# Attention scores from stacked high and low query parts, and one of four searches summed as signs on ScalarE

**Trace summary.** One profiled execution on the slowest core, in us unless ns is written; L12 is line 12 of the kernel. 1 busy time (PEld: TensorE's weight loads), 2 busy tenths in 40 slices (PEclk: granted clock), 3 DMA queues, 4 the chain that ended last, 5 costly groups with the idle time before them and its releaser, 6 DMA issues.

```text
span 829.1 us, 16341 instructions
## 1 busy us (share of the span) xinstructions
PE 716.3 (86%) x5986; PEld 642.1 (77%) x5986; DVE 530.6 (64%) x1210; ACT 295.6 (36%) x396; POOL 282.9 (34%) x288
## 2 busy tenths in 40 slices
PE   3525686999989949998998999999893999999996
PEld 2424585798989849898897899888782888888886
DVE  3826666866866885884885794893399444444442
ACT  1301121242542434343443253344441344444442
POOL 2501423344733822834644554534480000000000
PEclk9755566579978978996996998999996999999999
DMA  4851141142161035135134015113020122222211
GB/s 172 163 127 38 51 87 40 44 104 67 46 147 53 25 102 115 31 103 113 32 100 109 10 77 131 36 66 109 34 77 19 58 78 76 76 76 76 76 38 38
DMA packets 128850, 62.61 MB, mean 76 GB/s; under 512 B 101664, under 2 KB 119072, under 8 KB 128800
## 3 DMA queue, kind: packets, MB, share of 16 engines
q1 hardware_dynamic: 128800, 61.94, 27.9%
HBM read 34.51 MB, written 23.09 MB: 69 GB/s over the span
## 4 chain that ended last, share of the span: by engine, by line
PE 68%; DVE 14%; SPq 6%; issue 4%; DMA 4%; POOL 2%; ACT 1%; DVEq 0%; ACTq 0%; POOLq 0%
PE ps_l L343 7%; PE ps_y L343 7%; PE ps_y L344 6%; PE ps_y L345 6%; PE ps_l L345 6%; PE ps_l L344 6%; PE ps_m L615 6%; PE ps_m L691 4%; PE ps_s L343 4%; PE ps_s L603 4%; PE ps_s L345 3%; PE ps_s L344 3%; DVE ind L1255 2%; DMA xa<-in_x 2%; PE ps_m L653 2%
## 5 line engine op out<-in xcount | busy, mean ns | idle before, releaser
L907 ACT ACTIVATE region_b<-ps_l,bias 128x512 f32<-128x512 f32 x128 | 88.0, 688 | 206.9 <-PE ps_l L345 203.8
L343 PE MATMUL ps_y<-w_hi,region_c_hi 128*128 128x256 f32 x512 | 148.1, 289 | 0.0
L344 PE MATMUL ps_y<-w_lo,region_c_hi 128*128 128x256 f32 x512 | 145.7, 284 | 0.0
L345 PE MATMUL ps_y<-w_hi,region_c_lo 128*128 128x256 f32 x512 | 145.6, 284 | 0.0
L1050 POOL TENSOR_TENSOR region_c_lo<-region_b,region_c_hi 128x512 fp32r<-128x512 f32 x64 | 95.3, 1500 | 109.5 <-ACT region_c_hi L910 104.9
L343 PE MATMUL ps_l<-x2s_hi,w_hi 128*128 128x512 f32 x256 | 111.9, 437 | 15.2 <-DVE x2s_lo L1112 14.8
L1255 DVE TENSOR_SCALAR ind<-key,cand 128x2048 bf16<-128x2048 uint16 x124 | 110.9, 937 | 0.1
L345 PE MATMUL ps_l<-x2s_hi,w_lo 128*128 128x512 f32 x256 | 105.7, 413 | 0.0
L344 PE MATMUL ps_l<-x2s_lo,w_hi 128*128 128x512 f32 x256 | 105.7, 413 | 0.0
L1561 DVE TENSOR_TENSOR region_c_lo<-region_b,region_c_hi 128x512 fp32r<-128x512 f32 x64 | 44.3, 692 | 95.8 <-ACT region_c_hi L910 95.8
L343 PEld LDWEIGHTS ps_y<-w_hi,region_c_hi 128*128 128x128 f32 x512 | 98.5, 192 | 3.0
(11 more groups left out here) (171 smaller groups left out, 1230.0 us busy)
## 6 DMA issues: line engine op xcount, KB each, us to landing
acc_scr<-acc SPq DMA_DIRECT2D x8, 514.0 KB, 5.0
acc<-acc_scr SPq DMA_DIRECT2D x8, 514.0 KB, 3.4
xa<-in_x SPq DMA_DIRECT2D x8, 512.0 KB, 5.6
q_scr<-qn_hi SPq DMA_DIRECT2D x16, 256.0 KB, 4.5
q_scr<-qn_lo SPq DMA_DIRECT2D x16, 256.0 KB, 4.9
qs_hi<-q_scr SPq DMA_DIRECT2D x8, 512.0 KB, 4.1
qs_lo<-q_scr SPq DMA_DIRECT2D x8, 512.0 KB, 5.1
x<-in_x SPq DMA_DIRECT2D x32, 128.0 KB, 3.4
```

The costliest lines, as they stand in the source:

```text
L343: eng.matmul(out_ap, a[0], b[0], start=first, stop=False)
L344: eng.matmul(out_ap, a[0], b[1], start=False, stop=False)
L345: return eng.matmul(out_ap, a[1], b[0], start=False, stop=last)
L907: act.activation(g[:, f % 4, :], ps_l[:, f % 2, :], ACT.Gelu_apprx_tanh, bias=bias[:, e, f:f + 1]).then_inc(s["gelu"].handle, 1)
```

**Timings so far.**

- median of 3 runs: 831.45 us (830.91 to 840.44)
- profiled execution, its own time: 830.88 us
- profiled execution, span: 829.1 us
- mean granted TensorE clock: 0.873
- TensorE matmuls busy: 716.3 us (86%)
- VectorE busy: 530.6 us (64%)
- ScalarE busy: 295.6 us (36%)
- GpSimd busy: 282.9 us (34%)
- chain that ended last: TensorE 68%, VectorE 14%

**Task.**

```python
x = x + xattn(layernorm(x), ctx, mask)
x = x + ffn(layernorm(x))

# xattn: Q, K, V are reshaped to (b, H, -1, DK) with H = 16, DK = 16
QK_T = einsum('bhqd,bhkd->bhqk', Q, K) * mask
attn = softmax(QK_T) / sqrt(DK)
out = einsum('bhqk,bhkd->bhqd', attn, V)      # then @ Wp + bp

# ffn: the perturbed weights of experts 1 to 7
s = sort(abs(w).ravel()); k = n * 0.1 / 2
tier = where(abs(w) >= s[n - k], -1, where(abs(w) <= s[k - 1], 1, 0))
w_perturbed = w + 0.8 * w * tier
probs = softmax(h @ Wr + br)                  # h: the layernorm with gamma and beta
out = probs[0] * expert0(x) + sum(probs[1:]) * expert_perturbed(x)
```

**Change tried.** The 128 contraction rows of a score matmul now hold the high parts of four heads' queries (64 rows) above the low parts of the same heads (64 rows). The keys of the four heads lie twice on these rows, and one matmul with the high keys and one with the low keys, 256 columns each, make all four products; eight heads take four such matmuls. The first batch's keys go through DRAM like the others, where they had been laid out directly. The fourth of the four large searches is no longer compared on VectorE and counted on TensorE: one ScalarE activation takes the sign of candidate minus key and sums it along the row, and VectorE makes the count of the sum. The candidates are half-integers, so that no sign is zero. The calls in the bodies of all engines stand in another order, and the third step's counts move from ahead of the first body into it. GpSimd's part of the body, which is left out below, is reordered in the same way.

```diff
-                sp.dma_start(qs[n][:].bitcast(F32),
-                             q_scr[n, b].rearrange("h d c r -> (h d) (c r)").rearrange("(m p) s -> p m s", p=P)).then_inc(q_in.handle, 16)
...
+                sp.dma_start(qs[n * HP:(n + 1) * HP].bitcast(F32),
+                             q_scr[n, b].rearrange("h d c r -> (h d) (c r)").rearrange("(m p) s -> p m s", p=HP)).then_inc(q_in.handle, 16)
+
+        def load_context(b):
             wait(sp, s_product, b - 1)
-            for h in range(0 if first else HH):
-                rows_h = slice(DK * h, DK * h + DK)
-                sp.dma_start(kbd[rows_h, :, :, h, :].rearrange("p n c k -> p (n c) k").bitcast(F32),
-                             kh_scr[b, rows_h].rearrange("p (n k) -> p n k", k=CT)).then_inc(k_in.handle, 16)
+            for n in range(2):
+                for h in range(H // QG):
+                    to = n * HP + DK * h
+                    sp.dma_start(kbd[to:to + DK, :, :, h, :].rearrange("p n m k -> p (n m) k").bitcast(F32),
+                                 kh_scr[b, DK * h:DK * h + DK].rearrange("p (n k) -> p n k", k=CT)).then_inc(k_in.handle, 16)
...
-        load_first_keys()
         for n in range(2):
-            for c in range(DC):
-                sp.dma_start(kh_scr.rearrange("b p (n c k) -> n c p b k", n=2, c=DC)[n, c],
-                             kT[n][:, c].rearrange("p (b k) -> p b k", k=CT).bitcast(F32)).then_inc(kh_out, 16)
+            for m in range(QG):
+                half_rows = slice(HP * (m % 2), HP * (m % 2) + HP)
+                sp.dma_start(kh_scr.rearrange("b p (n m k) -> n m p b k", n=2, m=QG)[n, m],
+                             kT[n][half_rows, m // 2].rearrange("p (b k) -> p b k", k=CT).bitcast(F32)).then_inc(kh_out, 16)
         sp.wait_ge(kv_biased, 2 * KC)
         sp.dma_start(v_scr.rearrange("b t d -> (b t) d").rearrange("(k p) d -> p k d", p=P), kv[:, 1]).then_inc(kv_out, 16)
         sp.wait_ge(kv_out, 32)
-        load_context(0, first=True)
+        sp.wait_ge(kh_out, 16 * 2 * QG)
+        load_context(0)
...
-            elif (j, m) in ((1, 1), (2, 0)):
-                wait(pe, x2T_ready, b - 1)
+            else:
+                if j == 2:
+                    wait(pe, x2T_ready, b - 1)
                 wait(pe, s_masked, b, DC * (j - 1) + m + 1)
-            else:
-                wait(pe, s_masked, b, DC * (j - 1) + m + 1)
-            three(pe, ps_s[:, m, :], [t[:, m, j * P:(j + 1) * P] for t in qs],
-                  [kbd[:, n, m].rearrange("p h k -> p (h k)") for n in range(2)]).then_inc(s_product.handle, 1)
+            for g in (2 * m, 2 * m + 1):
+                for n in range(2):
+                    mm = pe.matmul(ps_s[:, m, (g % 2) * D:(g % 2) * D + D], qs[:, g, j * P:(j + 1) * P],
+                                   kbd[:, n, g].rearrange("p h k -> p (h k)"), start=n == 0, stop=n == 1)
+            mm.then_inc(s_product.handle, 1)
...
-        for s in range(4):
+        for s in range(3):
             count(0, s)
         pe.wait_ge(proj_lo[3], 1)
-        pe.wait_ge(k0_lo_in, 16 * HH)
         wait(pe, q_lo, 0)
         scores(0, 0, 0)
         scores(0, 0, 1)
         total(0)
         scores(0, 1, 0)
         scores(0, 1, 1)
-        for s in range(4):
+        for s in range(3):
             count(1, s)
         scores(0, 2, 0)
         scores(0, 2, 1)
@@ -749,8 +748,6 @@
         for c in range(DC):
             mm = pe.matmul(ps_m[:, 0, 0:E], ones[:], bw[:, c, :], start=c == 0, stop=c == DC - 1)
         mm.then_inc(route_sum, 1)
-        for s in range(4):
-            count(2, s)
         pe.wait_ge(route_ready, 1)
 
         def body(i, rnd, first=False, last=False, turn=False):
@@ -783,64 +780,69 @@
                 if not last:
                     scores(i + 1, j, m)
 
-            if not turn:
-                total(k - 1)
-            else:
-                total(k)
+            p = k if turn else k - 1
...
             turn_probs(i, 0, last)
             h(0)
             if not last:
                 turn_queries_input(i + 1)
+            count(p, 0)
+            count(p, 1)
             h(1)
+            count(p, 2)
+            turn_probs(i, 1, last)
             values(i, 0)
-            c(0, 0, 1, 2, 3)
-            turn_probs(i, 1, last)
-            h(2)
-            t(0)
+            total(p)
             if not last:
                 queries(i + 1)
+            c(0, 0)
             values(i, 1)
             turn_probs(i, 2, last)
-            c(1, 0, 1, 2, 3)
+            c(0, 1)
+            h(2)
+            c(0, 2)
             turn_probs(i, 3, last)
             values(i, 2)
-            t(1)
             h(3)
+            t(0)
+            values(i, 3)
+            h(4)
+            turn_output(i)
             o(0)
-            values(i, 3)
             o(1)
-            turn_output(i)
-            h(4)
+            project(i, 0)
+            project(i, 1)
+            c(1, 0)
             h(5)
-            c(2, 0)
-            project(i)
-            c(2, 1)
-            o(2)
             s(0, 0)
-            c(2, 2)
+            c(1, 1)
             s(0, 1)
             h(6)
             s(1, 0)
-            c(2, 3)
+            c(1, 2)
+            s(1, 1)
             h(7)
-            t(2)
+            t(1)
+            o(2)
             turn_x2(i)
             o(3)
-            s(1, 1)
-            r(0, 1)
-            c(3, 0)
             s(2, 0)
-            c(3, 1)
+            c(2, 0)
+            r(0)
+            c(2, 1)
+            r(1)
+            c(2, 2)
+            s(2, 1)
+            r(2)
+            s(3, 0)
             o(4)
+            r(3)
             o(5)
-            c(3, 2)
-            s(2, 1)
-            c(3, 3)
-            s(3, 0)
-            r(2, 3)
+            t(2)
             s(3, 1)
             o(6)
             o(7)
...
+        def sum_signs(k, rnd):
+
+            wait(act, cand_step, k - 1)
+            act.activation(ind[3][:], key[:, key_of[rnd][3], :], ACT.Sign, bias=cand[:, 3:4], scale=-1.0,
+                           accum_out=signs[:]).then_inc(signs_summed.handle, 1)
...
+        act.wait_ge(state_ready, NS + 5)
+        act.wait_ge(key_ready, 6)
+        sum_signs(0, 0)
         probs(0, 0)
+        sum_signs(1, 0)
         probs(0, 1)
+        sum_signs(2, 0)
 
         def body(i, rnd, first=False, last=False, turn=False):
             def more_gelu(f):
                 if not first:
                     gelu(0, i - 1, f)
 
+            k = step_of(i, rnd)
+
+            def cmp(n):
+                if (n or not turn) and not (n and last):
+                    sum_signs(k + n, rnd)
+
             turned(i, 0)
             probs(i, 2)
-            probs(i, 3)
+            if not last:
+                high_queries_input(i + 1)
             if not first:
                 router_exp(i - 1)
-            if not last:
-                high_queries_input(i + 1)
             more_gelu(0)
             turned(i, 1)
+            more_gelu(1)
             if not last:
                 high_queries(i + 1)
+            probs(i, 3)
             turned(i, 2)
-            more_gelu(1)
+            cmp(0)
             turned(i, 3)
             more_gelu(2)
             more_gelu(3)
             high_output(i)
             more_gelu(4)
+            if turn:
+                act.wait_ge(key_ready, 16)
+                act.wait_ge(state_ready, NS + 12)
+            cmp(1)
             more_gelu(5)
             more_gelu(6)
             if first:
                 act.wait_ge(w_lo, 2)
                 act.wait_ge(key_ready, 8)
             copy_x2(i)
+            cmp(2)
+            more_gelu(7)
             high_x2(i)
-            more_gelu(7)
             if not last:
                 probs(i + 1, 0)
                 probs(i + 1, 1)
+            cmp(3)
...
-            dve.tensor_copy(cnt[:, 0:4], ps_m[:, 1, 0:4]).then_inc(cnt_ready.handle, 1)
+            dve.tensor_copy(cnt[:, 0:3], ps_m[:, 1, 0:3]).then_inc(cnt_ready.handle, 1)
+            wait(dve, signs_summed, k)
+            dve.tensor_scalar(cnt[:, 3:4], signs[:], 0.5, float(WN // 2), ALU.mult, ALU.add).then_inc(cnt_ready.handle, 1)
...
-                decide(k)
-                second_round()
-            else:
-                decide(k - 1)
-            cmp(0, 0, 1, 2, 3)
+            p = k if turn else k - 1
+
             if not last:
                 low_queries_input(i + 1)
+            top_scores(i, 3)
+            counts(p)
+            decide(p)
+            if turn:
+                second_round()
+            cmp(0, 0)
             normalise_output(i, 0)
-            cnts(0)
-            if not isinstance(i, int) or i + 2 < B:
-                wait(dve, x_in, i + 2)
-                stats(0, i + 2, xa)
-            dec(0)
-            cmp(1, 0, 1)
             if not last:
                 low_queries(i + 1)
-            cmp(1, 2, 3)
+            cmp(0, 1)
             normalise_output(i, 1)
-            cnts(1)
-            normalise_output(i, 2)
```

(105 more changed lines are left out.)

12 lines of the change are left out of this document (1 added, 11 removed).

**Effect.** Change in run time: -5.8%.

The changed kernel takes 782.58 us in the median (779.6 to 792.11) against 831.18 us before: a ratio of 0.9419, 95% interval 0.9364 to 0.9474. That is 48.6 us off, where 29 us were forecast. The profiled execution has a span of 780.7 us and a mean granted clock of 0.899.

The account below looks back on a forecast made before the run. TensorE was taken to bound the pipelined bodies (88 to 570 us). Scores 15 us, counts 14 and order 4, less 4 for gelu waits, sum to 29 us off: 802 us, range 784 to 822.

Parts of the forecast that it names:

- the reason that the forecast gave: In the pipelined bodies: what shortens TensorE's own stream should shorten the span; 29 us in sum.
- the order: Turning body: low query input goes ahead of the second round's set-up on VectorE; 4 us won of a 10.6 us wait.
- the comparison: On VectorE: one comparison per step is lost; no gain in time was put on it.
- The counts: On TensorE: one search in four leaves, 15.7 us of one-column matmuls, some 14 us of it inside the bodies.
- The scores: In the bodies: 56 calls, each 0.72 to 0.48 us, save 13 us, about 15 us at the granted clock 0.85.
- the forecast's rule: In the bodies: what shortens TensorE's own stream should shorten the span about one for one.
- The sign passes: On ScalarE: about 1.9 us per 2048-element pass, some four per body, 7.6 us on a mostly idle engine.
- The 4 us taken back for gelus: New waits of gelus behind a sign pass on ScalarE cost 4 us of the gain.
- The rival: Sign passes wait for the search's decision and hold gelus: 28 holds of 2.5 us, about 872 us; slower by over 2%: 0.08.
- The turning body: TensorE's wait for xhT_lo behind the second round's set-up on VectorE shortens; 4 us won.
- The first keys: Ahead of the first mask: loading the first keys through scratch reaches it at about the same time.

**Why the prediction was right in its direction and too small in its size.**

The forecast was 802 us, in a range of 784 to 822 us; the kernel took 782.58 us. The direction was right: TensorE does bound the bodies, and work was taken off it. The gain was 48.6 us instead of 29 us, and the range was missed by 1.4 us.

**The main cause of the outcome.** The four ordinary bodies (those with the expert, the search and the scores, and without the set-up of the search's second round) went from 62 to 66 us each to 55 us, 38.8 us together, because TensorE there runs at full clock (1.00) and almost without waits. Before, it had waited 3 us in three of them for the low query parts (what the high parts of the queries leave over, made on VectorE) and had run 10.5 to 14 us of each at 1.2 GHz. The slow stretches cost about 22 us, an estimate: TensorE was busy for 50 us in them, 7 us of that with counts, which hardly take longer at the lower clock (64 of them 1.75 instead of 1.60 us), and the rest took twice its time. The waits were 8.8 us, and the work taken off is some 14 us (a body: four sets of sixteen counts at 0.41 us, and eight calls of scores at 0.54 instead of 0.76 us, each to the start of what follows). Together that is 45 us. Given back are 3.4 us as short waits that the new order has and some 3 us in the expert's output blocks (12.8 instead of 12.1 us a body), which leaves the 38.8 us within 1 us. So the work taken off, the reason that the forecast gave, is less than a third of the 45 us.

**The term that failed: the order.** It was sized at 4 us, from one wait in the turning body (the one with the set-up), and the granted clock of 0.85 was carried over as if it were fixed. With the scores stacked and the signs summed but the old order kept, the kernel took 809.98 us; so on top of these two the order is worth 3.2%, about 26 us. Nearly all of that lies in the four ordinary bodies, which take 244.7 us at 0.87 to 0.94 in the old order and 220.0 us at 1.00 in the new one. The mistake was to take the clock of this stretch as given: the same work in another order had another clock. Two single moves in the changed kernel show how. One VectorE call moved behind three others brought the wait for the low query parts back (3.4 us a body), the clock down to 0.89 to 0.92 in the ordinary bodies and the time up to 825.64 us. Three counts put back together with the other matmuls of few columns, without a new wait of that kind, gave 803.62 us; but most of these 21 us lie in the turning body and in the one behind the ordinary bodies, and two of the four ordinary bodies stayed at 1.00.

**The order does not work alone, and the terms do not add.** With the old scores and all four comparisons on VectorE, the new order took 837.08 us, 0.7% more than before: TensorE then waits 13.5 us for comparisons. With the stacked scores it took 813.57 us (8.9 us of such waits), with the signs 800.27 us, with both 782.58 us (4.0 us of such waits). The signs take a comparison of about 1 us off VectorE in each step, and a set of counts off TensorE; which of the two shortens this wait was not tested, but the wait is one for VectorE. The forecast priced the comparison at nothing, with VectorE busy for only 349 of 482 us. Singly the scores bring 0.3%, the signs 1.6% and the order -0.7%, 1.2% in sum; together they bring 5.8%.

**The counts** were sized right as work: the signs alone took the kernel to 816.94 us, 1.6%, about 13 us (interval 0.6 to 2.6%), against 14 us forecast inside the bodies. On top of the order and the stacked scores the signs are worth 3.7% (813.57 to 782.58 us), which a price for the counts alone does not hold.

**The scores** were forecast at 15 us. Alone they brought nothing that can be measured (827.68 us, ratio 0.997, interval 0.9927 to 1.0014), while on top of the order and the signs they are worth 2.3% (800.27 to 782.58 us). The size per call was right (a call took 0.70 to 0.79 us to the start of what follows, and takes 0.46 to 0.57). In the old order the time went back to the clock: with the stacked scores alone the mean granted clock was 0.858 against 0.874, worth up to 13 us by estimate. So the forecast's rule, that what shortens TensorE's stream shortens the span about one for one, did not hold there.

**The sign passes** cost 1998 ns each, as the 1906 ns of an activation of that size suggested, and a read of the sum of 193 ns behind each. The Trainium skill's figure for it (ScalarE: Activation LUTs, "What ACT_TABLE_LOAD costs": about 1990 ns for 2048 elements with a bias held in a tile) agrees with the trace. The 4 us taken back for gelus held behind them were not seen in the changed kernel: between 93 and 488 us no wait of TensorE for a gelu is listed. With the signs in the old order there were such waits, 4.8 us in six places. The rival, 2.5 us lost at each pass and 872 us in all, did not come about: ScalarE did wait 22.6 us for decisions in six places, but VectorE waited only 0.3 us for the sums, and TensorE not at all.

**The turning body** won 2.1 us of the 4 us forecast, and not by a shorter wait: one of 10.4 us for the low query input (xhT_lo) went, and one of 11.65 us for the first normalised output came, behind the same set-up; what was won is TensorE's busy time, 56.3 instead of 59.7 us. With the set-up cut in two the body took 65.35 us, and with a block of twelve 256-column matmuls also moved between the late matmuls of few columns the kernel took 777.31 us.

**The first keys**, which now go through DRAM, were forecast to reach the first mask at about the same time, and do: it is applied 69.2 us into the span, where it was 68.5 us, though the first scores start at 66.9 instead of 57.6 us.

**What stays open.** In a body that was not edited, the same matmuls in the same order fell to half clock in one kernel's profiled execution and not in another's, and a run of matmuls of few columns brought the fall in some bodies and not in others. So these runs do not say at what point the clock falls, only what stood ahead of it. In the old order, the low query parts made earlier and a dense block moved in between the matmuls of few columns did not hold the clock (819.83 us): where the block had stood, a wait of about 1 us for ScalarE was laid bare, and the clock fell there instead.

**What to carry to other kernels.**

When TensorE is recorded as busy but its granted clock is below 1.00, look for the stretch where it falls and at what stands ahead of it: here a run of matmuls with few columns, or a wait of some 3 us. A dense block moved in between was worth 6 us in one place (783.62 to 777.31 us) and nothing that can be measured in another (829.04 us), where it had covered a wait. Price an order by the waits and the clock that it sets, not by the instructions that it moves; and test the parts of a change together, since the order was worth -0.7% alone and 3.2% on top of the other two. A wait is set by the engine that ends last there: VectorE ended the waits for comparisons here, though it was idle for a quarter of the bodies.

**What the runs showed of the hardware that had not been expected.**

TensorE fell to 0.50 while it was recorded as busy without a gap: in the kernel with the set-up in two parts, the first ordinary body has 6.50 of 6.50 us busy at 0.50, with only counts, router products and scores of one to 256 columns around the fall. That body takes 58.06 us, against 55.06 us in the changed kernel without such a stretch.

One-column matmuls took nearly the same time at both levels of the clock: 64 counts 1.60 us at 1.00 and 1.75 us at 0.50, from their start to the start of what follows, where eight transposes went from a duration of 1.07 us to one of 1.97 us.

A VectorE comparison of 128 x 2048 keys took 0.69 us in some places and 1.48 us in others (four in 2.74 us at 428 us of the kernel before, two in 2.96 us at 438 us), so what one comparison less per step saves VectorE depends on the place.

The sign passes needed no load of a table of their own, though they run between exponentials and gelus; the loads went from 16 to 30 because the fourth part of each batch's exponentials now stands between two gelus, 1283 ns each. None of that is seen at TensorE: between 93 and 488 us it has no wait for a gelu or an exponential.
